# The x loads of a routed expert stage moved to ScalarE's queue, with 21 instead of 16 pairs of weights held and less of y cleared

**Profiler page.** The page is one execution under the profiler, slowest core; times in us unless marked ns, Lnnn a source line. Parts: engine busy times, 40 slices in busy tenths (PEclk is TensorE's granted clock), DMA queues, the critical chain, the costliest instruction groups (busy, mean ns, idle before and its releaser), DMA issues.

```text
span 412.2 us, 6607 instructions
## 1 busy us (share of the span) xinstructions
PE 254.2 (62%) x1926; PEld 210.0 (51%) x1926; DVE 251.3 (61%) x893; ACT 139.3 (34%) x395; POOL 156.4 (38%) x193
## 2 busy tenths in 40 slices
PE   5898179037811600079999989987999679940000
PEld 1345068036800500068888768876888558830000
DVE  0799999989386300038669869973457446633331
ACT  2263344316634500014444434442444224420000
POOL 2632113013267777777300000000627443067770
PEclk9999999758965555569999999998999998995555
DMA  4899968999636999949999996585999999443332
GB/s 134 308 351 304 339 210 278 331 305 293 188 118 202 301 359 348 349 171 334 376 306 314 319 301 201 155 256 170 324 312 340 323 319 280 129 143 108 106 102 76
DMA packets 54131, 104.94 MB, mean 255 GB/s; under 512 B 8560, under 2 KB 12496, under 8 KB 54096
## 3 DMA queue, kind: packets, MB, share of 16 engines
q1 hardware_dynamic: 40784, 75.15, 58.1%
q0 software_dynamic: 6144, 16.79, 12.5%
q10 hardware_dynamic: 7168, 12.59, 9.6%
HBM read 54.86 MB, written 49.64 MB: 254 GB/s over the span
## 4 chain that ended last, share of the span: by engine, by line
PE 41%; DVE 17%; DMA 14%; SPq 13%; POOL 7%; issue 4%; ACT 2%; POOLq 0%; DVEq 0%; ACTq 0%
PE psum L811 18%; DMA gu_w<-expert_rows 12%; PE psum L819 11%; SPq L415 7%; POOL work L588 6%; SPq L414 5%; DVE work L1098 5%; DVE top L1094 5%; PE psum L799 4%; PE psum L700 3%; DVE stats L1069 2%; DMA work<-expert_y,gather_at 2%; PE psum L689 1%; PE psum L626 1%; DVE xs L1123 1%
## 5 line engine op out<-in xcount | busy, mean ns | idle before, releaser
L588 POOL DMA_INDIRECT work<-expert_y,gather_at x64 | 60.8, 950 | 141.0 <-DVE gather_at L1339 86.8
L1358 DVE COPY silu<-psum 128x192 f32<-128x192 f32 x128 | 45.7, 358 | 51.8 <-PE psum L799 47.5
L555 POOL DMA_INDIRECT expert_rows<-x_rows,place_at x64 | 62.6, 979 | 23.8 <-issue 23.8
L799 PE MATMUL psum<-ident,gu_w 96*128 96x96 f32 x256 | 43.3, 253 | 43.8 <-DMA gu_w<-expert_rows 43.6
L1014 ACT ACTIVATE up<-psum 96x96 f32<-96x96 f32 x128 | 31.7, 247 | 109.6 <-PE psum L811 109.3
L799 PEld LDWEIGHTS psum<-ident,gu_w 96*128 96x128 f32 x256 | 35.4, 143 | 63.8 <-issue 35.2
L1021 ACT COPY down_w<-psum 96x256 f32<-96x256 f32 x128 | 47.1, 368 | 27.2 <-PE psum L819 23.5
L1363 DVE TENSOR_TENSOR up<-up,psum 96x96 f32<-96x96 f32 x128 | 32.0, 250 | 39.5 <-ACT up L1014 33.5
L1345 DVE SCALAR_TENSOR_TENSOR scores<-work,pick_w,scores 128x256 f32<-128x256 f32 x64 | 30.7, 480 | 25.2 <-DMA work<-expert_y,gather_at 25.0
L819 PE MATMUL psum<-proj_t,up 96*96 96x256 f32 x128 | 38.4, 381 | 0.2 <-DVE up L1363 0.2
L811 PE MATMUL psum<-silu,wgu 128*96 128x96 f32 x256 | 28.4, 256 | 0.2 <-DVE silu L1358 0.2
(11 more groups left out here) (205 smaller groups left out, 488.9 us busy)
## 6 DMA issues: line engine op xcount, KB each, us to landing
expert_y<-empty_rows SPq DMA_DIRECT2D x1, 14592.0 KB, 122.9
expert_rows<-empty_rows SPq DMA_DIRECT2D x1, 12288.0 KB, 59.7
gu_w<-expert_rows SPq DMA_DIRECT2D x64, 192.0 KB, 13.7
expert_y<-down_w ACTq DMA_DIRECT2D x64, 192.0 KB
wgu<-in_L_ffn_w_gate_up SPq DMA_DIRECT2D x12, 384.0 KB, 7.2
proj_t<-in_L_ffn_w_down SPq DMA_DIRECT2D x24, 192.0 KB, 13.2
base<-in_L_ffn_w_gate_up SPq DMA_DIRECT2D x6, 384.0 KB, 9.1
adj<-in_L_ffn_w_gate_up SPq DMA_DIRECT2D x6, 384.0 KB
```

What stands on the lines that cost most here:

```text
L555: pool.indirect_dma_start(rows_dram, bass.IndirectOffsetOnAxis(ap=place_at[:, t, k:k + 1], axis=0), x_rows[:, t, :], None).then_inc(placed ...
L588: pool.indirect_dma_start(gathered[:, n % G_RING], None, y_dram[0:Y_MAIN + Y_OVER] if t < HT else y_dram, bass.IndirectOffsetOnAxis(ap=gat ...
L799: last = pe.transpose(psum[:, h, k * CAP:(k + 1) * CAP], x_slots[p % X_RING][:, h, k * P:(k + 1) * P], ident[0:CAP, 0:CAP])
L1358: dve.tensor_copy(x_slots_t[:, u % 2].rearrange("p k n -> p (k n)"), psum[:, u % 2, 0:KC * CAP]).then_inc(xt_copied, 1)
```

**Old kernel.**

| What | Value |
|---|---|
| time, median of 3 runs | 413.08 us (412.09 to 413.31) |
| the profiled execution | 413.94 us, its span 412.2 us |
| busy PE / DVE / POOL / ACT | 254.2 / 251.3 / 156.4 / 139.3 us |
| clear of expert_rows | 12,288 KB, 59.7 us from issue to landing |
| clear of expert_y | 14,592 KB, 122.9 us from issue to landing |
| x load of a pair, median | 192 KB, 13.7 us from issue to landing |
| scatter of x rows, median | 6.1 us from issue to landing |
| all traffic | 104.94 MB, mean 255 GB/s |

**Reference program.**

```python
x = x + jnp.tanh(g_ffn[1]) * _L1_ffn_ref(_layernorm(x, axis=-1), gate_w, w_gate, w_up, w_down)

def _L1_ffn_ref(hidden_states, gate_w, w_gate, w_up, w_down):
    x = hidden_states.reshape(-1, 256)
    probs = jax.nn.softmax(x @ gate_w, axis=-1)
    top_vals, top_idx = jax.lax.top_k(probs, 8)
    top_vals = top_vals / jnp.sum(top_vals, axis=-1, keepdims=True)
    rw = jnp.zeros((T, 64)).at[jnp.arange(T)[:, None], top_idx].set(top_vals)
    h = _silu(jnp.einsum('th,ehi->tei', x, w_gate)) * jnp.einsum('th,ehi->tei', x, w_up)   # 64 experts, 96 inner
    return jnp.einsum('tei,eih->th', h * rw[:, :, None], w_down)
```

**Patch.** X loads of the first 12 pairs stay on SyncE, ahead of the weights from pair 15 on; those of the other 52 are issued by ScalarE, ahead of a y store. The weights have 21 slots, 7 of them in an own buffer (4 before). The second half uses the 21 pairs still held. Of expert_y the overflow part and three pairs are cleared, 9,024 KB by the shapes in place of 14,592 KB, after the first 7 pairs of weights were issued.

```diff
-W_RING = 16
+W_RING = 21
+X_FIRST = 12
-            later_y = y_dram[Y_MAIN:].rearrange("(e p h) d -> p e (h d)", p=CAP, h=2)
-            sp.dma_start(later_y, empty_rows[0:CAP]...).then_inc(y_cleared, 16)
+            def clear_y(first, last):
+                part = y_dram[first:last].rearrange("(e p h) d -> p e (h d)", p=CAP, h=2)
+                sp.dma_start(part, empty_rows[0:CAP]...).then_inc(y_cleared, 16)
...
             emptied(sp, F_SCORE[B - 1])
-            for p in range(4):
+            for p in range(7):
                 load_weights(p)
+            clear_y(0, Y_OVER)
+            clear_y(y_row(PAIRS - 3), y_row(PAIRS - 1) + 2 * CAP)
             sp.wait_ge(var_ready, layernorm_count(1, B - 1))
-            for p in range(4, 10):
+            for p in range(7, 13):
                 load_weights(p)
             sp.wait_ge(bank_filled, F_XNT[B - 1] + 1)
-            for p in range(10, 12):
-                load_weights(p)
-            sp.wait_ge(ebias_ready, NT)
-            sp.wait_ge(bank_filled, F_YT[B - 1] + 1)
-            for p in range(12, W_RING):
+            for p in range(13, 15):
                 load_weights(p)
             sp.wait_ge(bank_filled, F_UP[2 * NE0 - 1] + 1)
-            for p in range(X_RING):
-                load_rows(p)
-            for p in range(PAIRS):
-                ...  # run_over, load_rows(p + X_RING), load_weights(p + W_RING)
+            for p in range(X_FIRST):
+                load_first_rows(p)
+            ...
+            for p in range(15, 19):
+                load_weights(p)
+            ...
+            for p in range(19, W_RING):
+                load_weights(p)
+            for p in range(W_RING, PAIRS):
+                ...  # run_over at p == NP
+                load_weights(p)
...
# ScalarE
+            def load_rows(p):
+                n = p % X_RING
+                ...  # waits for the scatters at X_FIRST and NP
+                act.wait_ge(xt_filled, 2 * (p - X_RING) + 2)
+                act.dma_start(x_slots[n]..., rows_dram[pair_row(p):pair_row(p) + 2 * CAP]...).then_inc(x_landed[n], 16)
             for u in range(UNITS):
                 silu_gate(u)
                 if u:
                     copy_y(u - 1)
-                if u >= 3 and u % 2:
-                    store_y(u // 2 - 1)
+                if u % 2:
+                    if X_FIRST <= u // 2 + X_RING < PAIRS:
+                        load_rows(u // 2 + X_RING)
+                    if u >= 3:
+                        store_y(u // 2 - 1)
```

More of the change, by code:

```diff
@@ L76, in w_slot @@
     def w_slot(p):
-        return p % W_RING if p < NP else W_RING - 1 - (p - NP) % W_RING
+        return (p if p < NP else NP - 1 - pair_of_experts(p)) % W_RING
     def w_round(p):
-        return p // W_RING + 1 if p < NP else NP // W_RING + (p - NP) // W_RING
+        return p // W_RING + 1 if p < NP else len(range(w_slot(p), NP, W_RING)) + (p - NP) // W_RING
     rows_dram = nc.dram_tensor("expert_rows", [NR * REGION + 2 * CAP, D], F32, kind="Internal").ap()
@@ L86, in y_row @@
     def y_row(p):
-        return pair_of_experts(p) * 2 * CAP + (0 if p < NP else Y_MAIN + Y_OVER)
+        return Y_OVER + pair_of_experts(p) * 2 * CAP + (0 if p < NP else Y_MAIN)
     with ExitStack() as stack:
@@ L190, in gated_layers_kernel @@
         WG, WD = 2 * KC * 2 * I1, 2 * D
-        wgu_own = sb("wgu", [P, 1, 4 * WG])
-        homes = [flat(t) for t in (base, adj, sim, xn, pen, y0_t)]
-        wgu_at = [flat(wgu_own)[:, n * WG:(n + 1) * WG] for n in range(4)]
+        wgu_own = sb("wgu", [P, 1, 7 * WG])
+        wd_own = sb("wd", [P, 1, 3 * WD])
+        homes = [flat(t) for t in (base, adj, sim, xn, pen, y0_t, xs)]
+        wgu_at = [flat(wgu_own)[:, n * WG:(n + 1) * WG] for n in range(7)]
         for home in homes:
             wgu_at += [home[:, n * WG:(n + 1) * WG] for n in range(2)]
[L196 to L199, removed]
+        proj_flat, pen_b_flat, wd_flat, ctx_flat = flat(proj_rows), flat(pen_b), flat(wd_own), flat(ctx_rows)
+        in_home = [home[0:I1, 2 * WG:2 * WG + WD] for home in homes]
+        wd_at = [proj_flat[0:I1, n * WD:(n + 1) * WD] for n in range(8)] + [wd_flat[0:I1, n * WD:(n + 1) * WD] for n in range(3)]
+        wd_at += [ctx_flat[0:I1, 0:WD], in_home[0], in_home[1], in_home[2]]
+        wd_at += [in_home[3], in_home[4], pen_b_flat[0:I1, 0:WD], in_home[5], pen_b_flat[0:I1, WD:2 * WD], in_home[6]]
         wgu = [w.rearrange("p (h k n) -> p h k n", h=2, k=KC) for w in wgu_at]
@@ L404, in _ @@
                          empty_rows[0:CAP].rearrange("p (a n) -> p a n", a=1).to_broadcast([CAP, PAIRS, 2 * D])).then_inc(rows_cleared, 16)
-            later_y = y_dram[Y_MAIN:].rearrange("(e p h) d -> p e (h d)", p=CAP, h=2)
-            sp.dma_start(later_y, empty_rows[0:CAP].rearrange("p (a n) -> p a n", a=1).to_broadcast(list(later_y.shape))).then_inc(y_cleared, 16)
+            def clear_y(first, last):
+                part = y_dram[first:last].rearrange("(e p h) d -> p e (h d)", p=CAP, h=2)
+                sp.dma_start(part, empty_rows[0:CAP].rearrange("p (a n) -> p a n", a=1).to_broadcast(list(part.shape))).then_inc(y_cleared, 16)
             def load_weights(p):
@@ L415, in load_weights, with load_first_rows @@
                 sp.dma_start(wd[n].rearrange("p h d -> p (h d)"), w_down[e].rearrange("p h d -> p (h d)")).then_inc(w_landed[n], 16)
-            def load_rows(p):
+            def load_first_rows(p):
                 n = p % X_RING
@@ L420, in load_rows @@
                     sp.wait_ge(placed_a[p], 16 * 2 * HT)
-                if p == NP:
-                    for placed in placed_b:
-                        sp.wait_ge(placed, 16 * HB * TOP_K_EXPERTS)
                 if p >= X_RING:
@@ L447, in run_over @@
                     sp.wait_ge(over_y_ready, j + 2)
-                    sp.dma_start(y_dram[bass.ds(j * CAP + Y_MAIN, CAP)], over_y).then_inc(over_landed, 16)
+                    sp.dma_start(y_dram[bass.ds(j * CAP, CAP)], over_y).then_inc(over_landed, 16)
                 return total_over
             emptied(sp, F_SCORE[B - 1])
-            for p in range(4):
+            for p in range(7):
                 load_weights(p)
+            clear_y(0, Y_OVER)
+            clear_y(y_row(PAIRS - 3), y_row(PAIRS - 1) + 2 * CAP)
             sp.wait_ge(var_ready, layernorm_count(1, B - 1))
-            for p in range(4, 10):
+            for p in range(7, 13):
                 load_weights(p)
             sp.wait_ge(bank_filled, F_XNT[B - 1] + 1)
-            for p in range(10, 12):
-                load_weights(p)
-            sp.wait_ge(ebias_ready, NT)
-            sp.wait_ge(bank_filled, F_YT[B - 1] + 1)
-            for p in range(12, W_RING):
+            for p in range(13, 15):
                 load_weights(p)
             sp.wait_ge(bank_filled, F_UP[2 * NE0 - 1] + 1)
-            for p in range(X_RING):
-                load_rows(p)
-            for p in range(PAIRS):
[L468 to L473, removed]
+            for p in range(X_FIRST):
+                load_first_rows(p)
+            sp.wait_ge(bank_filled, F_YT[B - 1] + 1)
+            sp.wait_ge(ebias_ready, NT)
+            for p in range(15, 19):
+                load_weights(p)
+            sp.wait_ge(x3_ready, NT)
+            sp.wait_ge(x_rows_ready, NT)
+            for p in range(19, W_RING):
+                load_weights(p)
+            for p in range(W_RING, PAIRS):
+                if p == NP:
+                    for placed in placed_b:
+                        sp.wait_ge(placed, 16 * HB * TOP_K_EXPERTS)
                     load_over_rows(0)
@@ L476, in _ @@
                     sp.sem_inc(over_landed, 1)
-                if p + W_RING < PAIRS:
-                    load_weights(p + W_RING)
+                    sp.wait_ge(y_cleared, 32)
+                    total_over = run_over()
+                load_weights(p)
             for n in [HT * TOP_K_EXPERTS - HT + t for t in range(HT)] + [PICKS - HT + t for t in range(HT)]:
@@ L1036, in store_y @@
                 if p == NP:
-                    act.wait_ge(y_cleared, 16)
+                    act.wait_ge(y_cleared, 32)
                 act.dma_start(y_dram[y_row(p):y_row(p) + 2 * CAP].rearrange("(p h) d -> p (h d)", h=2),
                               y_slots[n].rearrange("p h d -> p (h d)")).then_inc(y_landed[n], 16)
+            def load_rows(p):
+                n = p % X_RING
+                if p == X_FIRST:
+                    for placed in placed_a:
+                        act.wait_ge(placed, 16 * 2 * HT)
+                if p == NP:
+                    for placed in placed_b:
+                        act.wait_ge(placed, 16 * HB * TOP_K_EXPERTS)
+                act.wait_ge(xt_filled, 2 * (p - X_RING) + 2)
+                act.dma_start(x_slots[n].rearrange("p h d -> p (h d)"),
+                              rows_dram[pair_row(p):pair_row(p) + 2 * CAP].rearrange("(p h) d -> p (h d)", h=2)).then_inc(x_landed[n], 16)
             for u in range(UNITS):
```

(3 more changed lines are left out.)

**Forecast.** Ahead of the expert stage SyncE's one queue was taken to bound the kernel, with GpSimd's scatters the next limit. 413 us less 18 for the earlier start and 9 for waits within the stage gave 386 us, range 379 to 397.

**After the run.** Run time went down by 3.0%.

The changed kernel takes 400.85 us at the median of 4 runs (399.73 to 402.3), against 413.19 us before in runs on the same chip: a ratio of 0.9704, with a 95% interval of 0.9665 to 0.9744. That is 12 us faster, where 27 us were forecast, and outside the range of 379 to 397 us. (Each profile is of a single execution; that of the experiment with the longer clear took 418.75 us, above its kernel's median of 415.81 us.)

A forecast was written before the change was run, and what follows sets the result against it.

The forecast's parts named there:

- The start: Ahead of the expert stage: x loads not behind weights and a 5.6 MB shorter clear start pair 3 18 us earlier.
- The stage: Within the expert stage: fewer weight loads and x no longer queued behind weights give back 9 us of TensorE's waits.
- the risk named: Expert loop: 52 ScalarE issues block at 1.93 us each, cost about 35 us, give 420 us; chance of slower 0.03.
- What follows the stage: Behind the last pair: the gathers stay as they are, with no time gained or lost.

**Why the prediction had the direction right and the size wrong.**

**The main cause, outright.** The 12 us are the difference of two effects. The expert stage starts 20.7 us earlier (pair 3, the first that needs the last of the first 32 scatters, at 167.09 us, 187.81 before), and takes 7.5 us longer (183.7 against 176.2 us from there to its last gate and up matmul). Most of the first, 17.7 us, comes from the shorter clear of expert_y: with all of its second half cleared again, and everything else of the change left in, pair 3 began at 184.76 us and the kernel took 415.81 us, no faster than before. The second comes from the four slots that hold y, the result of a pair, until its store has landed: with eight of them, and nothing else altered, the stage took 166.6 us and the kernel 385.43.

**The start: right, and a little better than forecast.** The prediction was that x loads no longer wait behind weights, that the clear is 5.6 MB shorter, and that pair 3 would then start near 170 us, when the 32nd scatter and its x load have landed: 18 us earlier. Pair 3 began at 167.09 us. The chain that ended last now runs through GpSimd's scatters, the landing of the last of them (2.40 us) and one x load (2.42 us); both landings are shorter than the 6.1 and 3 us that I had counted, while the DMA engines are busy for a share of only 0.59 from 150 to 170 us, against 1.04 before. What the prediction left open was the weight of the two reasons. The run with the longer clear settles it: with the rest of the change in place, the clear is worth 17.7 of the 20.7 us. The first weights behind it take 7.31 us to issue with the short clear, and 40.41 with the long one; in the kernel before, such an issue took 62.83 us. The prediction counted the clear's bytes, and read SyncE's queue as held up by issues of up to 1.93 us; this one long issue it did not have. The new order of the first 12 x loads alone, with the short clear kept, was not tried.

**The stage: the step that failed.** The prediction gave back 9 us of TensorE's waits, because x loads would not queue behind weights and ten weight loads of 0.59 MB fall away. Measured, the stage became 7.5 us longer, a miss of 16.5 us. Of the weight loads only five fell away: 43 pairs of weights are loaded in place of 48, and the run with the longer clear, which clears as much as the kernel before, moves 101.99 MB in place of 104.94. The waits for x loads did go: 13.7 us of them before, none behind pair 3's start after. But the step put the wait for y slots at nothing, and this wait rose from 3.6 to 25.3 us. It looked at what x leaves, not at what it joins: the y stores. From 175 to 235 us the DMA queues of the changed kernel stand as follows (q1 is SyncE's, q10 ScalarE's, q0 GpSimd's; packets, MB, share of 16 engines):

```profile
q1 hardware_dynamic: 4319, 9.44, 46.0%
q10 hardware_dynamic: 4567, 8.01, 40.1%
q0 software_dynamic: 1156, 3.15, 14.5%
```

8.01 MB in 60 us are 134 GB/s. A pair takes 2.56 us on TensorE when nothing stalls, and its x and y are 2 x 192 KB, 0.39 MB: 154 GB/s. SyncE meanwhile fetched weights far ahead of their use: those of the first half, pairs 0 to 31, were all issued by 210 us, and pair 36 was reached at 266. So ScalarE's queue fell behind, and a y store landed in about 9 us. With eight slots, where ScalarE hardly waited, its queue moved no more than 8.43 MB in the same 60 us, or 141 GB/s, so it was not the waiting that made it slow:

```profile
q10 hardware_dynamic: 4792, 8.43, 42.3%
```

With four slots, ScalarE comes back by the program to a slot three pairs after the store was issued, 7.7 us later: it waited 25.3 us in all, and with it silu, VectorE and TensorE. The page "DMA: Bandwidth & Descriptors" of the Trainium skill says, under "Issuing engines are not separate DMA queues", that DMAs of several issuing engines run on the same 16 DMA engines and interleave there. This case's trace agrees: the three shares above add up to all of the engines, and from 185 to 205 us they moved 380 GB/s with eight y slots and 381 with four.

Two runs bear the reading out. Without the 22 pairs of weights loaded in the loop, the y wait was 3.9 us and the kernel took 387.25 us. With the x loads put back on SyncE, the y wait was 3.0 us, but TensorE waited 22.0 us for x loads in place of 9.0 (behind pair 3's start 11.9 in place of none), and the kernel took 399.47 us, as with the change. The move to ScalarE's queue thus exchanged one late transfer for another. The 9 us that the prediction counted were there to be had: with eight y slots the stage was 9.6 us shorter than before the change.

**ScalarE's issues: the risk named was not the one that came.** The strongest case for slower was that ScalarE would be blocked by issuing, at up to 1.93 us each. That came only in small part:

```profile
L1057 ACTq DMA_DIRECT2D gu_w<-expert_rows x52: 330/331/348, 173.3 to 331.2; - x52
...
L1045 ACTq DMA_DIRECT2D expert_y<-down_w x64: 322/439/1370, 155.5 to 352.8; - x64
```

Its x issues took 0.33 us each at the median and its y issues 0.44. A few y issues took up to 1.37 us, and y issues are 2.1%, or 4.2 us, of the chain from 165 to 365 us; with the x loads back on SyncE none took over 0.41. What blocked ScalarE for longer was the landing of its own stores. Its 71.6 us of waiting for TensorE were read as room for more work, but such room says nothing of how soon a slot comes free.

**What follows the stage** was forecast to stay as it is, and did: 48.1 us against 48.2.

**What to carry to other kernels.**

When a load is moved to another queue, add up what that queue then has to carry for each step, compare it with what it gets while the other queues are full, and count the slots of everything that already uses it: a slot must outlast the landing time of the busy stretch, not of the quiet one. A wait for a DMA that disappears from one engine should be looked for on the queue that took the DMA over. And where a large clear shares a queue with loads that are on the path, its bytes count even if it is issued long before: look for the issue right behind it that takes tens of microseconds.

**What the runs showed of the hardware.**

The last part of a large clear drained slowly. In the run with all of the second half cleared, the 5.70 MB more held up the next issue by 33 us, twice the 17 us that they would take at 340 GB/s. Busy time by stretch of that run:

```profile
105.00:125.00 20.00, 8.06 (x76) 7.42 (x73) 12.82 (x62) 9.92 (x29) 9.59 (x13) 0.82 0.95 274
125.00:145.00 20.00, 7.39 (x42) 6.02 (x42) 10.01 (x50) 9.62 (x25) 15.81 (x19) 0.50 0.64 203
```

While SyncE still stood at that issue, until 143.89 us, the DMA engines were busy for a share of 0.64 and moved 203 GB/s. SyncE's queue accounted for 1.90 MB of these 20 us. The kernel before shows it too, from 110 to 120 us, while SyncE stood at its issue of 62.83 us:

```profile
110.00:120.00 10.00, 4.20 (x42) 3.77 (x41) 8.85 (x42) 4.11 (x11) 4.51 (x6) 0.87 0.40 135
```

It would fit this that for part of the time only some of the engines still had work of this queue, and SyncE could issue nothing to the others. No run shows that, and why the engines are not all busy is open.

The y stores landed later with eight slots (12.0 us at the median) than with four (6.1 us), and yet the kernel with eight was faster: landing time by itself is no measure of harm.
